# Five stages in one program per engine, handed over by counted semaphores

**Trace summary.** The page is one execution under the profiler, slowest core; times in us unless marked ns, Lnnn a source line. Parts: engine busy times, 40 slices in busy tenths (PEclk is TensorE's granted clock), DMA queues, the critical chain, the costliest instruction groups (busy, mean ns, idle before and its releaser), DMA issues. The chain is left out here.

```text
span 3282.3 us, 47514 instructions
## 1 busy us (share of the span) xinstructions
PE 3105.7 (95%) x17964; PEld 1179.9 (36%) x17964; DVE 2016.0 (61%) x2341; ACT 1425.0 (43%) x979; POOL 1095.2 (33%) x1110
## 2 busy tenths in 40 slices
PE   6795999999999999999897999999999999999998
PEld 2342444444444444444343222222222222222222
DVE  5562333333333333333246999999999999999997
ACT  2231111111111111111144777676767677676764
POOL 2324344444444444444342222222222222222222
PEclk9997999999999999999898999999999999999999
DMA  7656787777777777877421999888889999888887
GB/s 179 149 127 179 169 181 182 183 182 183 178 182 183 184 182 185 182 184 182 115 68 55 187 199 200 193 194 191 195 193 197 190 202 200 192 195 193 192 194 150
DMA packets 485704, 578.66 MB, mean 176 GB/s; under 512 B 362352, under 2 KB 362352, under 8 KB 485552
## 3 DMA queue, kind: packets, MB, share of 16 engines
q0 software_dynamic: 106576, 377.81, 51.8%
q1 hardware_dynamic: 378976, 198.77, 25.5%
HBM read 214.70 MB, written 41.94 MB: 78 GB/s over the span
## 5 line engine op out<-in xcount | busy, mean ns | idle before, releaser
L1215 DVE SCALAR_TENSOR_TENSOR w_w<-mask_tile,w_w 128x2048 f32<-128x2048 int8 x512 | 1157.9, 2285 | 62.0 <-ACT w_w L1189 61.9
L1189 ACT ACTIVATE w_w<-w_psD,neg_unit 128x2048 f32<-128x2048 f32 x512 | 1007.7, 1968 | 416.6 <-PE w_psD L1297 352.5
L1311 PE MATMUL w_psO<-w_w,feats 128*64 128x512 f32 x4096 | 993.6, 606 | 0.0
L614 PE MATMUL a_psS<-hT_hi,a_gT 128*128 128x512 f16 x2048 | 619.9, 381 | 37.7 <-DMA a_gT<-g_dram 21.8
L1158 POOL DMA_DIRECT2D w_partial<-w_w x400 | 342.5, 856 | 812.1 <-DVE w_w L1215 616.4
L647 ACT ACTIVATE a_scores<-a_scores,a_neg_max 128x4096 f32<-128x4096 f32 x32 | 118.7, 3710 | 843.8 <-DVE a_neg_max L683 843.8
L677 DVE CUSTOM_DVE_ANT_0 a_scores<-a_psS,a_adj,a_row_scale 128x512 f32<-128x512 f32 x256 | 192.2, 751 | 403.7 <-PE a_psS L614 334.1
L578 POOL TENSOR_SCALAR a_flags<-a_strip 128x1024 int8<-128x1024 f32 x128 | 356.6, 2786 | 186.8 <-DMA a_strip<-adjT 183.9
L1311 PEld LDWEIGHTS w_psO<-w_w,feats 128*64 128x64 f32 x4096 | 248.8, 136 | 397.5 <-issue 382.0
L614 PE MATMUL a_psS<-hT_lo,a_gT 128*128 128x512 f16 x1024 | 389.9, 381 | 0.0
L625 PE MATMUL a_psU<-v_hi,a_pT_lo 128*128 128x512 f16 x1024 | 388.1, 379 | 0.0
(11 more groups left out here) (181 smaller groups left out, 2104.5 us busy)
## 6 DMA issues: line engine op xcount, KB each, us to landing
w_partial<-w_w POOLq DMA_DIRECT2D x448, 512.0 KB, 6.9
a_strip<-adjT POOLq DMA_DIRECT2D x128, 512.0 KB, 5.4
a_adj<-adj SPq DMA_DIRECT2D x128, 512.0 KB, 4.8
mask_tile<-mask_dram SPq DMA_DIRECT2D x64, 512.0 KB, 5.4
mask_dram<-a_flags POOLq DMA_DIRECT2D x128, 128.0 KB, 2.9
q_xh<-x POOLq DMA_DIRECT2D x32, 256.0 KB, 3.2
g_dram<-q_g_rows POOLq DMA_DIRECT2D x32, 256.0 KB, 2.7
a_x_in<-x POOLq DMA_DIRECT2D x32, 256.0 KB, 4.1
```

Source lines behind the costliest of these rows:

```text
L614: mm = pe.matmul(psS[c % 2][:, :], gT[:, b.parity, g, t * P:(t + 1) * P], res[hT][:, t, c * TPC:(c + 1) * TPC, :], start=(i == 0), stop=(i ...
L1189: act.activation(w[:, slot, :, :], psD[:, :].rearrange("p (a m) -> p a m", a=GH), ACT.Exp, scale=res["neg_unit"][:, :]).then_inc(exped, 1)
L1215: dve.scalar_tensor_tensor(out=w[:, slot, :, :], in0=mask_tile[:, i % MASK_SLOTS, g % MASK_BLOCKS, :].unsqueeze(1).broadcast_to([P, GH, MC ...
L1311: mm = pe.matmul(psO[pair][F * i:F * i + F, :], feats[:, k, F * head:F * head + F], w[:, slot, 2 * pair + i, :], start=(k == 0), stop=(k = ...
```

**Starting point.**

| | us |
|---|---|
| median of three runs | 3282.73 (3280.07 to 3284.61) |
| the profiled execution's own time | 3283.91 |
| span of the profiled execution | 3282.3 |
| TensorE matmuls busy | 3105.7 (95%) |
| VectorE busy | 2016.0 (61%) |
| ScalarE busy | 1425.0 (43%) |
| GpSimd busy | 1095.2 (33%) |
| granted TensorE clock, mean | 0.983 |

**Computes.**

```python
h = jnp.maximum(_layernorm(x), 0.0)
scores = (h @ W_Q) @ (h @ W_K).T * adj / sqrt(512)
x = x + softmax(scores, axis=1) @ (h @ W_V)

h = jnp.maximum(_layernorm(x), 0.0)
mask = (adj > 0)
for head in range(8):
    feats = h @ kernels[head]
    a_s, a_n = feats @ attn_self[head], feats @ attn_neigh[head]
    diff = a_s[:, None] - a_n[None, :]
    dense = jnp.exp(-(diff * diff)) * mask
    dense = dense / (dense.sum(axis=1, keepdims=True) + EPS)
    outs.append(dense @ feats + biases[head])
x = x + jnp.maximum(concatenate(outs), 0)
```

**Change tried.** One block holds all five stages, so each engine has one program with the five parts behind each other. Four semaphores, `projected`, `attended`, `featured` and `termed`, are allocated once. At the end of its part each of the five engines adds one to the stage's semaphore; at the beginning of the next part each waits until that semaphore stands at five. In `distance_terms` VectorE and ScalarE also wait for their own last writes before they add. The small block for the identity stays as it was.

```diff
+ENGINES = 5
-def project_rows(nc, ident, x, wqT, wkT, wvT, res):
+def project_rows(nc, block, ident, x, wqT, wkT, wvT, res):
-        block = stack.enter_context(nc.Block())
         @block.sync
         def _(sp):
             for b in range(BLOCKS):
                 turn_h(b)
+            sp.sem_inc(res["projected"], 1)
         @block.gpsimd
             for i in range(2):
                 pool.wait_ge(stored[i], 16 * BLOCKS // 2)
                 pool.wait_ge(hT_loaded[i], 32 * BLOCKS // 2)
+            pool.sem_inc(res["projected"], 1)
...
-def attend(nc, ident, res):
+def attend(nc, block, ident, res):
-        block = stack.enter_context(nc.Block())
         @block.sync
         def _(sp):
+            sp.wait_ge(res["projected"], ENGINES)
...
             pipeline(sp, step, 1)
+            sp.sem_inc(res["attended"], 1)
...
         @block.vector   # distance_terms
             for i in range(0, 4 * ROUNDS, 2):
                 keep(dve.tensor_copy, dve, i, kept[0])
+            dve.wait_ge(kept[0], 2 * ROUNDS)
+            dve.sem_inc(res["termed"], 1)
         @block.scalar
             for i in range(1, 4 * ROUNDS, 2):
                 keep(lambda out, in_: act.activation(out, in_, ACT.Copy), act, i, kept[1])
+            act.wait_ge(kept[1], 2 * ROUNDS)
+            act.wait_ge(warmed, 1)
+            act.sem_inc(res["termed"], 1)
...
 def program(...):
-    with nc.sbuf_tensor("ident", [P, P], F32) as ident, nc.sbuf_tensor("moments", [P, 2 * BLOCKS], F32) as moments:
+    with ExitStack() as gate_stack, nc.sbuf_tensor("ident", [P, P], F32) as ident, nc.sbuf_tensor("moments", [P, 2 * BLOCKS], F32) as moments:
+        gates = {name: gate_stack.enter_context(nc.semaphore(name)) for name in ("projected", "attended", "featured", "termed")}
         make_identity(nc, ident)
+        block = gate_stack.enter_context(nc.Block())
-            res = {"x": x, "adj": adj, "adjT": adjT, ...
+            res = gates | {"x": x, "adj": adj, "adjT": adjT, ...
-            project_rows(nc, ident, x, wqT, wkT, wvT, res)
-            attend(nc, ident, res)
+            project_rows(nc, block, ident, x, wqT, wkT, wvT, res)
+            attend(nc, block, ident, res)
```

More of the change, by code:

```diff
@@ L294, in _ @@
                     root((s + EARLY) // SPAN)
+            act.sem_inc(res["projected"], 1)
         @block.vector
@@ L441, in _ @@
             dve.wait_ge(val_low, BLOCKS)
+            dve.sem_inc(res["projected"], 1)
         @block.tensor
@@ L483, in _ @@
                     project(psY, s - LAG, m_parts, y_ready)
-def attend(nc, ident, res):
+            pe.sem_inc(res["projected"], 1)
+def attend(nc, block, ident, res):
     TURN = 1024
@@ L561, in _ @@
             pipeline(sp, step, 1)
+            sp.sem_inc(res["attended"], 1)
         @block.gpsimd
         def _(pool):
+            pool.wait_ge(res["projected"], ENGINES)
             def load_strip(b, q):
@@ L604, in _ @@
                 pool.wait_ge(s, 16 * STRIPS // 2 * BLOCKS)
+            pool.sem_inc(res["attended"], 1)
         @block.tensor
         def _(pe):
+            pe.wait_ge(res["projected"], ENGINES)
             def score(b, c):
@@ L638, in _ @@
             pipeline(pe, step, 1)
+            pe.sem_inc(res["attended"], 1)
         @block.scalar
         def _(act):
+            act.wait_ge(res["projected"], ENGINES)
             def step(at):
@@ L655, in _ @@
             pipeline(act, step, 0)
+            act.sem_inc(res["attended"], 1)
         @block.vector
         def _(dve):
+            dve.wait_ge(res["projected"], ENGINES)
             def step(at):
@@ L715, in _, with graph_rows @@
             dve.wait_ge(stat_step, 3 * BLOCKS)
-def graph_rows(nc, ident, st, terms, res):
+            dve.sem_inc(res["attended"], 1)
+def graph_rows(nc, block, ident, st, terms, res):
     XS = 4
@@ L748, in _ @@
         def _(sp):
+            sp.wait_ge(res["attended"], ENGINES)
             for b in range(BLOCKS):
@@ L757, in _ @@
                         sp.dma_start(asn[:, i, :], res[name].partition_broadcast(P)).then_inc(a_loaded, 16)
+            sp.sem_inc(res["featured"], 1)
         @block.scalar
         def _(act):
+            act.wait_ge(res["attended"], ENGINES)
             def normalize(b):
@@ L789, in _ @@
                 copy_feats(b)
+            act.sem_inc(res["featured"], 1)
         @block.vector
         def _(dve):
+            dve.wait_ge(res["attended"], ENGINES)
             dve.tensor_scalar(var[:, :], moments[:, :, 1], LN_EPS, None, ALU.add).then_inc(var_ready, 1)
@@ L823, in _ @@
             dve.wait_ge(t_ready, BLOCKS)
+            dve.sem_inc(res["featured"], 1)
         @block.tensor
         def _(pe):
+            pe.wait_ge(res["attended"], ENGINES)
             def turn(b):
@@ L846, in _ @@
                 mm.then_inc(y_ready, 1)
+            pe.sem_inc(res["featured"], 1)
         @block.gpsimd
         def _(pool):
+            pool.wait_ge(res["attended"], ENGINES)
             pool.wait_ge(norm_step, 6)
@@ L862, in _, with distance_terms @@
             pool.wait_ge(filled, 1 + len(NEAR_ONES) + len(FAR_ONES))
-def distance_terms(nc, ident, st, terms, res):
+            pool.sem_inc(res["featured"], 1)
+def distance_terms(nc, block, ident, st, terms, res):
     S, T = 0, 1
@@ L929, in _ @@
         def _(pool):
+            pool.wait_ge(res["featured"], ENGINES)
             pool.memset(ones[:, :], 1.0).then_inc(ones_ready, 1)
+            pool.sem_inc(res["termed"], 1)
         @block.sync
         def _(sp):
+            sp.wait_ge(res["featured"], ENGINES)
             for i in range(MASK_SLOTS):
@@ L937, in _ @@
                              ).then_inc(res["mask_loaded"][i], 16)
+            sp.sem_inc(res["termed"], 1)
         @block.vector
         def _(dve):
+            dve.wait_ge(res["featured"], ENGINES)
             dve.tensor_copy(ident_half[:, :], ident[:, :]).then_inc(piece, 1)
@@ L1001, in _ @@
                 keep(dve.tensor_copy, dve, i, kept[0])
+            dve.wait_ge(kept[0], 2 * ROUNDS)
+            dve.sem_inc(res["termed"], 1)
         @block.scalar
         def _(act):
+            act.wait_ge(res["featured"], ENGINES)
             act.wait_ge(ones_ready, 1)
@@ L1019, in _ @@
                 keep(lambda out, in_: act.activation(out, in_, ACT.Copy), act, i, kept[1])
+            act.wait_ge(kept[1], 2 * ROUNDS)
+            act.wait_ge(warmed, 1)
+            act.sem_inc(res["termed"], 1)
         @block.tensor
         def _(pe):
+            pe.wait_ge(res["featured"], ENGINES)
             pe.wait_ge(ones_ready, 1)
@@ L1039, in _, with aggregate @@
                 mm.then_inc(turned, 1)
-def aggregate(nc, ident, res):
+            pe.sem_inc(res["termed"], 1)
+def aggregate(nc, block, ident, res):
     MT = MC // P
@@ L1132, in _ @@
         def _(sp):
+            sp.wait_ge(res["termed"], ENGINES)
             for i in range(MASK_SLOTS, STEPS // MASK_BLOCKS):
@@ L1140, in _ @@
         def _(pool):
+            pool.wait_ge(res["termed"], ENGINES)
             pool.memset(pick[:, :, :], 0.0).then_inc(const_ready, 1)
@@ L1178, in _ @@
         def _(act):
+            act.wait_ge(res["termed"], ENGINES)
             def weigh(g):
@@ L1209, in _ @@
         def _(dve):
+            dve.wait_ge(res["termed"], ENGINES)
             def mask(g):
@@ L1289, in _ @@
         def _(pe):
+            pe.wait_ge(res["termed"], ENGINES)
             def distances(g):
@@ L1371, in resident @@
                 return stack.enter_context(nc.sbuf_tensor(name, shape, dt))
-            res = {"x": x, "adj": adj, "adjT": adjT, "mask_dram": mask_dram, "moments": moments, "g_dram": g_dram, "x1_dram": x1_dram,
+            res = gates | {"x": x, "adj": adj, "adjT": adjT, "mask_dram": mask_dram, "moments": moments, "g_dram": g_dram, "x1_dram": x1_dram,
                    "v_hi": resident("v_hi", [P, BLOCKS, D], F16), "v_lo": resident("v_lo", [P, BLOCKS, D], F16),
@@ L1383, in resident @@
                 return stack.enter_context(nc.sbuf_tensor(name, shape, dt))
-            res = {"feats": resident("feats", [P, BLOCKS, HEADS * F], F32),
+            res = gates | {"feats": resident("feats", [P, BLOCKS, HEADS * F], F32),
                    "near": resident("near", [P, GROUPS, N], F16), "far": resident("far", [P, GROUPS, N], F16),
@@ L1394, in program @@
                     nc.sbuf_tensor("terms", [P, 2, HEADS, PIECE_ROWS, BLOCKS], F16) as terms:
-                graph_rows(nc, ident, st, terms, res)
-                distance_terms(nc, ident, st, terms, res)
-            aggregate(nc, ident, res)
+                graph_rows(nc, block, ident, st, terms, res)
+                distance_terms(nc, block, ident, st, terms, res)
+            aggregate(nc, block, ident, res)
 def kernel(x, adj, L0_gnn_W_Q, L0_gnn_W_K, L0_gnn_W_V, L1_gnn_kernels, L1_gnn_attn_self, L1_gnn_attn_neigh,
```

**After the run.** About level: a run takes 0.23% less time than it did.

The changed kernel takes 3275.2 us (median of 8 runs, 3269.78 to 3276.15), the one before in the same comparison 3281.86 us (8 runs, 3280.07 to 3284.61): a ratio of 0.9977, 95% interval 0.9966 to 0.9987. That is 7.6 us less by the ratio (3281.86 x 0.0023), with 4.3 to 11.2 us inside the interval; the two medians lie 6.7 us apart.

The account below looks back on a forecast made before the run. TensorE was taken to set the pace inside the stages (3105.7 of 3282.3 us busy), with the change acting only at four handovers. Their gains sum to 8.9 us: 3282.7 - 8.9 = 3273.8 us; predicted 3274 us, range 3271 to 3282.5 us.

Parts of the forecast that it names:

- three later boundaries: Attention to features, features to terms, terms to aggregation: handovers forecast to gain 0.6, 0.3 and 0.1 us.
- sum of 8.9 us: Forecast gain over all four stage handovers: 7.9 + 0.6 + 0.3 + 0.1 us.
- the first term: Projection to attention: of 10.76 us, 2.3 us landing and some 0.5 us semaphore stay; gain about 7.9 us, fully on the path.
- the likeliest outcome: Whole kernel: faster by over 0.2%, given a chance of 0.60.
- the 8.4 us: Projection to attention: time after the last store of g lands in which no transfer and no arithmetic runs.
- the doubt: Projection to attention: since three boundaries cost about 1 us or less, the 8.4 us may not be barrier and entry.
- the wrong rival: Projection to attention: late store signal or work into attention stays; only about 1.5 us go, 3281.2 us; chance about a third.
- The forecast way to slower: Attention's loop: each of 14 turns pays a 0.61 us stall, adding 8.5 us against 1.5 us gained; about 3290 us.

**Why the time came out as predicted, and where the reasoning missed.**

**The main cause.** The gain is the GpSimd drain at the end of the projection stage. In the kernel before every block ends with a drain on each engine, and GpSimd's took 7.895 us after its last store had landed, with all other engines idle. With this drain alone taken out of the kernel before, a barrier and separate programs kept, the time fell from 3283.0 to 3275.0 us; with a drain alone put back into the changed kernel, the time was 3282.0 us, as before the change. The change made the kernel 7.6 us faster (ratio 0.9977; medians 3281.86 and 3275.2 us) because joining the programs did away with the block's end and so with its drain.

**The size was forecast from the right place.** The prediction took the 10.76 us between the last store and attention's first transfer, left 2.3 us for the landing and half a microsecond for a semaphore, and counted 7.9 us as gain; the trace after shows 8.3 us, since the semaphore needs only 0.14 us beyond the landing (2.44 us in all). The three later boundaries were put at 0.6, 0.3 and 0.1 us and gave 1.03, 0.47 and 0.21 us. At the first of these three, 0.707 us was again a drain of GpSimd. The sum of 8.9 us stands against 10.0 us in the two traces; 3274 us was forecast and 3275.2 us measured. The forecast that the first term lies fully on the path held: TensorE's wait before attention's first matmul fell from 21.8 to 13.4 us. The ratio says 0.23% faster, in line with the likeliest outcome (over 0.2%), but its interval reaches down to 0.13%.

**The step that missed is what the 8.4 us were.** The 8.4 us from the landing of the last store to attention's first transfer were put down to the barrier and the entry into a new program, with the doubt that three boundaries of the same build cost about 1 us or less. That doubt was the right sign: barrier and entry cost 0.55 us at the first boundary (2.85 us with the drain alone taken away, less 2.3 us of landing), of the size of the two last boundaries (0.61 and 0.31 us). But the doubt was led to the wrong rival, a late signal of the store or work on the way into attention that would stay; given a third of the chances, it did not happen. GpSimd had seen the store land by 252.1 us. The instruction that stood between, the drain, was in the trace of the kernel before, under the line of the block's end. The timeline shows only work that counts as busy, so the gap looked empty. That the 8.4 us went all the same was partly luck: the change takes away the whole end of the block, so the number came out whichever part of it was the cost.

**The forecast way to slower did not come.** A stall of 0.61 us in each of attention's 14 loop turns would have added 8.5 us. Attention, from its first transfer to its last store, took 1361.1 us before and 1363.1 us after; the same stretch took 1361.6 us in the changed kernel with one drain put back and 1359.2 us in the kernel before without its first drain. So 2 us of difference are within the scatter among traces of both builds.

**Why 10.0 us in the traces are not 10.0 us in the medians.** The projection ends at a different time in each trace although its code up to there is the same: the last store of g was issued at 249.6 us before and 250.8 us after, and at 253.4 us in the kernel before without the drain. Against such scatter one pair of traces can't settle 2 us, and 10.0 us lies inside the interval of 4.3 to 11.2 us that the ratio gives.

**What to carry to other kernels.**

When all engines sit idle at a stage boundary and no transfer runs, read in the trace the instructions at the line of the block's end before naming the cause: here one drain on one engine was the boundary, and the barrier and the entry into a new program cost some half a microsecond. In this kernel GpSimd already waits for the semaphores of its last stores when its part ends. Ending that one block without the drain gave the whole measured gain (3275.0 us) with one parameter, against five stages joined into one program (3275.2 us); what joining adds at the other boundaries, 1.7 us in the traces, is not shown in the medians. And boundaries of one build differ: 10.76, 3.41, 0.61 and 0.31 us here, so each is read by itself.

**What the runs showed of the hardware.**

GpSimd's drain at the end of the projection went with the transfers that GpSimd had issued since its last drain: 7.9 us after 96, and 3.3 us after 40 in a run with another drain in the middle of the stage, though all of them had landed. All 96 are of 256 KB, so their count is not told apart from their bytes. The time since the last drain is a worse measure: in the same run two drains that came 139 and 134 us after the one before them went on for 2.3 and 1.2 us once their last transfer had landed, after 56 and 28 transfers. The rule does not hold for the whole kernel. At the end of attention the drain took 0.707 us after 320 transfers, and 0.718 us after 416 where the first drain had been taken out; at the kernel's end it took 2.671 us after 481 and 2.678 us after 897. What shortens it there was not tried and stays open. The drains of the kernel's end, in the trace before:

```profile
L1060 SPq DRAIN  x1: 122/122/122, 3214.5 to 3214.5; - x1
...
L1060 DVEq DRAIN  x1: 1231/1231/1231, 3274.3 to 3274.3; - x1
L1060 POOLq DRAIN  x1: 2671/2671/2671, 3279.4 to 3279.4; - x1
```

The Trainium skill ("VectorE: DVE Perf Modes", section "The DRAIN you can't avoid") tells of drains at a program's beginning and end that last a constant 12 ns or so on all five engines. At the very beginning of the kernel before, four engines come near it with 7 to 10 ns, and GpSimd does not, with 186 ns, where the measurement decides:

```profile
L1416 DVEq DRAIN  x1: 10/10/10, 0.1 to 0.1; - x1
L1416 ACTq DRAIN  x1: 8/8/8, 0.1 to 0.1; - x1
L1416 SPq DRAIN  x1: 7/7/7, 0.1 to 0.1; - x1
...
L1416 PEldq DRAIN  x1: 8/8/8, 0.3 to 0.3; - x1
...
L1416 POOLq DRAIN  x1: 186/186/186, 0.6 to 0.6; - x1
```

The drains at the ends of the five stages are not of one length: the shortest took 17 ns, on VectorE, and the longest 7.9 us, on GpSimd. So a drain's length is read at each place.
